# Segment sum of a graph layer with the one-hot as stationary operand in two column groups of TensorE

## The edit

- Aggregation: the one-hot (128 edges x 64 nodes) becomes the stationary operand and `h` (128 edges x 128 features) streams. Even tiles write PSUM partitions 0 to 63, odd tiles 64 to 127, in the same columns; each pair of partition halves holds sums with nodes on partitions.
- ACT copies these 128x128 sums to SBUF (`sums`). A further float32 product with `sums` as stationary operand and `pair` (two 64x64 identities above each other) turns them to features on partitions and joins the two halves. DVE's addition to `aggcnt` waits for that product.
- On PE the further product stands behind the pre-activation products of group j+2, and the second part of the picks of group j+1 moves behind both. `pre_done` becomes one semaphore for each group of the iteration.
- DVE makes `pick` in two portions, two of the five comparisons ahead of the addition to `aggcnt` and three behind it; the addition moves behind the parts of the node stage of steps 0, 2 and 3. ACT's `stage_copy` moves behind `onehot_T`.

```diff
@@ -128,6 +128,8 @@
         cnt_win = sb("cnt_win", [P, NG])
         cnt_use = sb("cnt_use", [P, NG, 2], BF16)
         ident16 = sb("ident16", [P, P], BF16)
+        pair = sb("pair", [P, WIN])
+        sums = [sb(f"sums{r}", [P, D]) for r in range(SUMS)]
         dstb = sb("dstb", [P, NG, GT * P], I32)
         win = sb("win", [P, NG, D])
         gath = sb("gath", [P, NG, GT, D])
...
@@ -572,9 +577,16 @@
                 nc.scalar.activation(idx[:, j, :], src_i[:, bass.ds(i * TILES + (TILES + j * GT), GT)],
                                      ACT.Copy).then_inc(idx_ready, 1)
 
+            def keep_sums(i, j):
+
+                act.wait_ge(agg_done, i * NG + (j + 1))
+                if not (first(i) and j < SUMS):
+                    act.wait_ge(shift_done, i * NG + (j + 1 - SUMS))
+                nc.scalar.activation(sums[j % SUMS][:, :], pagg[j % SUMS][:, 0:D], ACT.Copy).then_inc(sums_kept, 1)
+
             def silu(i, j):
                 if first(i):
-                    act.wait_ge(pre_done, j + 1)
+                    act.wait_ge(pre_done[j], 1)
                 else:
                     act.wait_ge(sum_done, i * NG + (j + 1 - NG))
                     act.wait_ge(agg_done, i * NG + (j + 1 - NG))
...
@@ -590,6 +602,8 @@
                 for j in range(NG):
                     if not (isinstance(i, int) and (i in (0, FINAL) or i == 1 and j == 0)):
                         next_idx(i, j)
+                    if near(i, j, -1):
+                        keep_sums(*near(i, j, -1))
                     if isinstance(i, int) and i == FINAL and j == CLOSE:
                         act.wait_ge(added, i * NG + CLOSE)
                         stage_copy(*in_turn(closed(i)))
...
@@ -597,13 +611,13 @@
                         silu(i, j)
                         break
                     silu(i, j)
-                    if j == CLOSE and closed(i) is not None:
-                        act.wait_ge(added, i * NG + CLOSE)
-                        stage_copy(*in_turn(closed(i)))
                     if first(i) and j == NG - 1:
                         next_idx(1, 0)
                     if near(i, j, 3) and not first(near(i, j, 3)[0]):
                         onehot_T(*near(i, j, 3))
+                    if j == CLOSE and closed(i) is not None:
+                        act.wait_ge(added, i * NG + CLOSE)
+                        stage_copy(*in_turn(closed(i)))
                     if j == 3 and closed(i) is not None:
                         stage_xg(*in_turn(closed(i)))
                     if j == 0 and closed(i, 1) is not None:
...
@@ -728,14 +743,16 @@
                 for c in range(GT):
                     mm = nc.tensor.matmul(pre[j][:, c * D:(c + 1) * D], lhsT=lhs[:, j, c * P:(c + 1) * P],
                                           rhs=win[:, j, :], start=True, stop=not (c == PC and j in PICKED))
-                if j in PICKED:
-                    if isinstance(i, int) and i == 1:
-                        for k in range(PIECES):
-                            pe.wait_ge(part_ready[k], 1)
-                    pe.wait_ge(pick_ready[PICKED.index(j)], i)
-                    picked_rows(j, 0, HALF)
-                else:
-                    mm.then_inc(pre_done, 1)
+                if not (j in PICKED):
+                    mm.then_inc(pre_done[j], 1)
+
+            def open_picks(i, j):
+
+                if isinstance(i, int) and i == 1:
+                    for k in range(PIECES):
+                        pe.wait_ge(part_ready[k], 1)
+                pe.wait_ge(pick_ready[PICKED.index(j)], i)
+                picked_rows(j, 0, HALF)
 
             def picked_rows(j, lo, hi):
 
...
@@ -780,14 +797,21 @@
                 if not (first(i) and j < SUMS):
                     pe.wait_ge(added, i * NG + (j + 1 - SUMS))
                 for c in range(GT):
-                    nc.tensor.matmul(pagg[j % SUMS][:, 0:WIN], lhsT=h[:, j, c, :], rhs=onehot[:, j, c, :],
-                                     start=(c == 0), stop=(c == GT - 1))
+                    half_of = (c % 2) * WIN
+                    nc.tensor.matmul(pagg[j % SUMS][half_of:half_of + WIN, 0:D], lhsT=onehot[:, j, c, :],
+                                     rhs=h[:, j, c, :], start=(c < 2), stop=(c >= 2))
                 pe.wait_ge(cnt_kept, i * NG + (j + 1))
                 for k in range(2):
-                    mm = nc.tensor.matmul(pagg[j % SUMS][:, WIN:2 * WIN],
+                    mm = nc.tensor.matmul(pagg[j % SUMS][:, D + WIN:D + 2 * WIN],
                                           lhsT=cnt_use[DE:P, j, k:k + 1].to_broadcast([WIN, P]),
                                           rhs=ident16[DE:P, DE:P], start=(k == 0), stop=(k == 1))
                 mm.then_inc(agg_done, 1)
+
+            def shift_sums(i, j):
+
+                pe.wait_ge(sums_kept, i * NG + (j + 1))
+                nc.tensor.matmul(pagg[j % SUMS][:, D:D + WIN], lhsT=sums[j % SUMS][:, :], rhs=pair[:, :],
+                                 start=True, stop=True).then_inc(shift_done, 1)
 
             def body(i):
                 for j in range(NG):
...
@@ -795,16 +819,21 @@
                         agg_products(*near(i, j, -1))
                     if j == 0 and closed(i, 1) is not None:
                         node_agg(*in_turn(closed(i, 1)))
-                    if near(i, j, 1) and (j + 1) % NG in PICKED and not first(near(i, j, 1)[0]):
-                        picked_rows((j + 1) % NG, HALF, NB).then_inc(pre_done, 1)
                     if near(i, j, 2) and not first(near(i, j, 2)[0]):
                         pre_products(*near(i, j, 2))
+                    if near(i, j, -1):
+                        shift_sums(*near(i, j, -1))
+                    if near(i, j, 1) and (j + 1) % NG in PICKED and not first(near(i, j, 1)[0]):
+                        picked_rows((j + 1) % NG, HALF, NB).then_inc(pre_done[(j + 1) % NG], 1)
+                    if near(i, j, 2) and (j + 2) % NG in PICKED and not first(near(i, j, 2)[0]):
+                        open_picks(*near(i, j, 2))
                     if j == 3 and closed(i) is not None:
                         node_x(*in_turn(closed(i)))
                         node_bias(*in_turn(closed(i)))
 
             with pe.If(bad_v == 0):
                 pe.wait_ge(prep, PREP)
+                pe.wait_ge(pair_ready, 1)
                 for j in range(NG):
                     turn_rows(j)
                     if j == 1:
...
@@ -873,6 +903,7 @@
                                     ALU.add).then_inc(prep, 1)
             done(5)
             nc.vector.tensor_copy(ident16[:, :], ident[:, :]).then_inc(prep, 1)
+            nc.vector.tensor_tensor(pair[:, :], ident[:, 0:WIN], ident[:, WIN:P], ALU.add).then_inc(pair_ready, 1)
             nc.vector.memset(biasw[:, :], 0.0).then_inc(prep, 1)
             for s in range(NS):
                 nc.vector.memset(cblk[s][:, :], 0.0).then_inc(prep, 1)
...
@@ -1070,30 +1101,31 @@
 
             def add_rows(i, j):
 
-                dve.wait_ge(pre_done, i * NG + (j + 1))
+                dve.wait_ge(pre_done[j], i + 1)
                 dve.wait_ge(gath_in[j], gathered(i, j))
                 z = pre[j][:, 0:gathers(j) * D].rearrange("p (c f) -> p c f", f=D)
                 nc.vector.tensor_tensor(z, z, gath[:, j, 0:gathers(j), :], ALU.add).then_inc(sum_done, 1)
 
-            def pick_sources(i, j):
+            def pick_sources(i, j, lo, hi):
 
 
                 q = PICKED.index(j)
                 dve.wait_ge(srcb_in[q], i * 16)
-                for b0 in range(0, NB, SPAN):
+                for b0 in range(lo, hi, SPAN):
                     pk = nc.vector.tensor_tensor(pick[q][:, b0:b0 + SPAN, :],
                                                  srcb[q][:, :].rearrange("p (a e) -> p a e", a=1)
                                                  .to_broadcast([P, SPAN, P]), node_ids[:, b0:b0 + SPAN, :],
                                                  ALU.is_equal)
-                pk.then_inc(pick_ready[q], 1)
+                if hi == NB:
+                    pk.then_inc(pick_ready[q], 1)
 
             def add_window(i, j, base):
 
-                dve.wait_ge(agg_done, i * NG + (j + 1))
+                dve.wait_ge(shift_done, i * NG + (j + 1))
                 if not (first(i) and j == 0):
                     dve.wait_ge(added, i * NG + j)
                 w = aggcnt[:, :, bass.ds(base, WIN)]
-                nc.vector.tensor_tensor(w, w, pagg[j % SUMS][:, 0:2 * WIN]
+                nc.vector.tensor_tensor(w, w, pagg[j % SUMS][:, D:D + 2 * WIN]
                                         .rearrange("p (a w) -> p a w", w=WIN), ALU.add).then_inc(added, 1)
 
             def norm_pair(b):
...
@@ -1115,25 +1147,28 @@
                         base = load_base(dve, *back)
                     if near(i, j, 1):
                         prepare(*near(i, j, 1))
-                    if back:
-                        add_window(*back, base)
                     if first(i) and j == 0:
```

(28 more changed lines are left out.)

## The program it belongs to

```python
# x (3125, 128), src and dst (53125,), dst sorted, edge_attr_64 (53125, 64); all float32
msg_in = concatenate([x[src], x[dst], edge_features], axis=-1)
messages = silu(msg_in @ W1 + b1) @ W2 + b2
aggregated = segment_sum(messages, dst, num_segments=3125)
count = segment_sum(ones(E), dst, num_segments=3125)
aggregated = aggregated / clip(count, 1.0)[:, None]
gate_in = concatenate([x, aggregated], axis=-1)
gate = sigmoid(gate_in @ Wg + bg)
transform = tanh(gate_in @ Wt + bt)
updated = gate * x + (1.0 - gate) * transform
normed = layernorm(updated) * gamma + beta
out = layernorm(x + normed)
```

## The kernel as it stood

| | |
|---|---|
| time, median of 3 runs | 521.21 us (520.07 to 522.27) |
| profiled execution, own time | 519.81 us |
| its span | 518.0 us |
| mean granted PE clock over the span | 0.984 of full speed |
| PE busy | 486.8 us, 94% |
| PE weight load busy | 461.5 us, 89% |
| DVE busy | 408.8 us, 79% |
| POOL busy | 355.0 us, 69% |
| ACT busy | 309.1 us, 60% |
| chain that ended last, share of PE | 88% |

### Its profile

The page is one execution under the profiler, slowest core; times in us unless marked ns, Lnnn a source line. Parts: engine busy times, 40 slices in busy tenths (PEclk is TensorE's granted clock), DMA queues, the critical chain, the costliest instruction groups (busy, mean ns, idle before and its releaser), DMA issues.

```text
span 518.0 us, 19288 instructions
## 1 busy us (share of the span) xinstructions
PE 486.8 (94%) x5946; PEld 461.5 (89%) x5946; DVE 408.8 (79%) x1297; ACT 309.1 (60%) x806; POOL 355.0 (69%) x372
## 2 busy tenths in 40 slices
PE   5877999999999999999999999999999999999960
PEld 5866999999999999999999999999999999999950
DVE  8764475877888888888888888888888888788876
ACT  3646566667466566656666665666666566666520
POOL 5685767777767777777777777777777777777400
PEclk9998999999999999999999999999999999999995
DMA  7955354554644454554445545444554554454300
GB/s 225 310 155 159 98 127 128 133 131 123 151 117 129 128 138 122 129 147 123 127 126 141 137 120 144 126 124 123 142 135 122 140 136 119 120 158 118 85 7 14
DMA packets 64599, 67.80 MB, mean 131 GB/s; under 512 B 20102, under 2 KB 44637, under 8 KB 64573
## 3 DMA queue, kind: packets, MB, share of 16 engines
q1 hardware_dynamic: 47453, 40.04, 27.5%
q0 software_dynamic: 11712, 24.01, 19.0%
q10 hardware_dynamic: 5408, 3.42, 2.4%
HBM read 62.53 MB, written 4.89 MB: 130 GB/s over the span
## 4 chain that ended last, share of the span: by engine, by line
PE 88%; DMA 4%; DVE 4%; SPq 2%; issue 1%; ACT 0%; DVEq 0%
PE pre L744 41%; PE pre L729 20%; PE pagg L783 17%; PE pagg L787 3%; PE pna L719 3%; DMA w1d<-in_W 2%; PE pnx L701 2%; DMA win<-pdst_d 1%; DMA src_d<-src 1%; PE pre L671 1%; SPq L365 1%; PE pnx L708 0%; PE pre L772 0%; DVE yst L1013 0%; DVE ysq L1011 0%
## 5 line engine op out<-in xcount | busy, mean ns | idle before, releaser
L463 POOL DMA_INDIRECT gath<-psrc_d,idx x350 | 338.8, 968 | 123.3 <-issue 88.5
L744 PE MATMUL pre<-parts,pick 128*128 128x128 bf16 x3750 | 226.0, 219 | 0.0
L744 PEld LDWEIGHTS pre<-parts,pick 128*128 128x128 bf16 x3750 | 215.7, 98 | 5.2
L581 ACT ACTIVATE h<-pre 128x512 f32<-128x512 f32 x104 | 61.7, 593 | 146.6 <-DVE pre L1076 142.3
L729 PE MATMUL pre<-win,lhs 128*128 128x128 f32 x800 | 114.3, 286 | 2.9 <-issue 2.9
L783 PE MATMUL pagg<-onehot,h 128*128 128x64 f32 x832 | 109.0, 274 | 0.7 <-issue 0.7
L1084 DVE TENSOR_TENSOR pick<-srcb,node_ids 128x640 bf16<-128x640 uint16 x250 | 107.2, 493 | 0.7
L783 PEld LDWEIGHTS pagg<-onehot,h 128*128 128x128 f32 x832 | 101.9, 193 | 3.6 <-issue 2.5
L729 PEld LDWEIGHTS pre<-win,lhs 128*128 128x128 f32 x800 | 97.7, 193 | 5.5 <-issue 3.0
L1076 DVE TENSOR_TENSOR pre<-pre,gath 128x512 f32<-128x512 f32 x100 | 62.7, 627 | 18.8 <-PE pre L744 10.4
L563 ACT ACTIVATE lhs<-dstb,base_col 64x512 f32<-64x512 int32 x104 | 74.0, 711 | 5.1 <-DMA lhs<-in_efT 4.5
(11 more groups left out here) (134 smaller groups left out, 341.7 us busy)
## 6 DMA issues: line engine op xcount, KB each, us to landing
dstb<-in_dst_flat SPq DMA_DIRECT2D x100, 128.0 KB
lhs<-in_efT SPq DMA_DIRECT2D x100, 128.0 KB
gath<-psrc_d,idx POOLq DMA_INDIRECT x350
win<-pdst_d SPq DMA_DIRECT2D x104, 32.0 KB
srcb<-src_d SPq DMA_DIRECT2D x50, 32.0 KB
xT_blk<-in_xT SPq DMA_DIRECT2D x25, 64.0 KB, 2.1
x_all<-in_x SPq DMA_DIRECT2D x25, 64.0 KB, 4.4
xT_all<-in_xT SPq DMA_DIRECT2D x6, 256.0 KB, 5.6
```

The lines of the kernel that those rows point to most:

```text
L463: nc.gpsimd.indirect_dma_start(out=gath[:, j, c, :], out_offset=None, in_=psrc_d, in_offset=bass.IndirectOffsetOnAxis(ap=idx[:, j, c:c + 1 ...
L581: nc.scalar.activation(h[:, j, :, :], pre[j][:, :].rearrange("p (c f) -> p c f", f=D), ACT.Silu).then_inc(h_ready, 1)
L744: mm = nc.tensor.matmul(pre[j][:, PC * D:(PC + 1) * D], lhsT=pick[PICKED.index(j)][:, b, :], rhs=parts[:, k, b, :], start=False, stop=(b = ...
```

## Measured

The edit cost 6.6% of the run time.

| | before | after |
|---|---|---|
| time, median | 521.74 us (520.07 to 522.66, 4 runs) | 555.37 us (552.48 to 556.23, 4 runs) |
| ratio after / before | | 1.0662, 95% interval 1.0629 to 1.0695 |
| span of the profiled execution | 518.0 us | 554.3 us |
| mean granted PE clock | 0.984 | 0.958 |
| PE busy | 486.8 us, 94% | 489.3 us, 88% |

What follows compares the result with a forecast made beforehand. PE was taken to bound the kernel; 0.33 us saved a group in the aggregation, less 0.22 and 0.03 us for the turning product, net 0.08 us 104 times, 8 us, gave 513 us, range 504 to 534 us.

Steps and rivals of the forecast that it cites:

- Step 1: Whole kernel: PE works without a gap, 18.0 us per four-group iteration; a change counts by the PE time it alters.
- Step 2: DVE and ACT: both have room for the copy of the sums and the new order, so no cost was put down.
- Step 3: Aggregation on PE: eight passes overlap across column groups, 0.55 us for 0.89 us, gaining 0.33 us a group; exchanging operands alone wins nothing.
- Step 4: Turning product on PE: two passes with 128-column weights add 0.22 us, its wait about 0.03 us.
- Step 5: Sum over PE's aggregation and turning product: net 0.08 us less, 104 times, 8 us in all.
- Step 6: Aggregation on PE, strongest counter-case: no overlap, turning product adds 0.25 us x 104 = 26 us, 547 us; slower given 0.34.

## Review

### Why the prediction was wrong: PE's work shrank as forecast, but the new order closed a loop with DVE

The prediction was 513 us with a range of 504 to 534 us, and the kernel took 555.37 us, against 521.74 us before.

**The main cause.** PE waits in each iteration for a result that the change moved back in DVE's order. The change puts DVE's three operations on the counts of a closed block (`cblk`) behind the output moments and two comparisons, and the last picks of group 1 on PE behind the pre-activations and the turning product. A product of PE at the end of each iteration (the bias product) reads `cblk`. In the changed kernel PE waits 1.07 us for it in an iteration, with 0.39 us until the next aggregation is under way, and in eight of 23 iterations its granted clock then falls from 1.00 to 0.50, which makes the pre-activation products take 1.71 us in place of 0.89 us. With DVE's addition and counts put back ahead of moments and comparisons in that one step, and nothing else, the changed kernel took 516.01 us, 0.991 of the kernel before. With DVE left as changed and PE's bias product put behind one aggregation, it took 519.15 us. The changed order without any column group took 562.84 us, and the same with the counts put first 523.23 us. So all of the loss, and more, comes with the order, most of it with the place of the counts; the column groups give part of it back. No run had the counts late with PE's order left as before, so how much of the loss needs both stays open.

**Why a wait of a us does not pass.** The path is a loop. DVE starts on group 1 when PE has done its last pick; it then needs 13.8 us until `cblk` is there (228.75 to 242.53 us), busy for 11.5 us of them and with no gap above 0.4 us; PE stands at the bias product, and from there it has an aggregation, the node product, the pre-activations, the turning product and the picks of group 1 to do, 5.4 us at full clock, before DVE can go on. That is 19.15 us an iteration, against 18.04 us before, whatever the rest of PE's work is. The two parts of the loss were measured: 1.1 us in each of 20 iterations is 22 us, and half clock in eight of them, at 1.65 us each (5.53 us, 303.10 to 308.63 us, for node product, pre-activations, turning product and picks, against 3.87 us for the same in the kernel with the counts put first), is 13 us. Together that is 35 us; the profiled span grew by 36.3 us.

**Step 1, "PE sets the time, and a change counts by what it adds to PE": right before, not after.** It held for the kernel before, where the chain was PE's without a gap. It was used for the changed kernel without a look at whether the new order keeps the gap-free chain.

**Step 2, "DVE and ACT have room for the new order": this step failed.** It stood there without a row and put the cost of the new order at nothing; all that speaks for it before is the share of busy time, 79% and 60%. Room on average is not slack at a point. In the kernel before the last operation on the counts ended at 265.99 us and the weight load of the product that reads them began 0.35 us later (266.34 us); the change puts two comparisons and the moments with their waits ahead of it. The two rows stood in the timeline of the kernel before and would have told it: 1.4 us more (298.78 to 300.21 us in the changed kernel's timeline) against 0.35 us of slack. ACT did have the room: its copy takes 0.28 us and delayed PE by 1.5 us in the whole run.

**Step 3, the aggregation: right in mechanism, near in size.** It was estimated that eight float32 passes in two column groups take five slots, 0.55 us in place of 0.89 us. They took 0.59 us. With all four tiles in one column group they took 1.02 us, so that it is the overlap that shortens them. By this, the Trainium skill's page "TensorEngine Tiling (Array Packing)", section "Key Properties", is borne out, where it says that different tiles can load weights and multiply in parallel. The same run contradicts one part of the step, that exchanging the operands alone changes nothing: without overlap the exchanged form took 1.02 us where the old one took 0.89 us.

**Step 4, the turning product: over-sized.** 0.25 us were put down (0.22 us for two passes, 0.03 us for a wait), and 0.17 us measured. PE waited 1.5 us for ACT's copies in the whole run, 0.01 us a group.

**Step 5, the sum, 0.08 us a group and 8 us in all: near in size once the wait is away, though its terms were off.** By the spacings the gain is 0.30 - 0.17 = 0.13 us in three groups of four; in the one behind the bias product it is none, since a gap of 0.27 us and eight passes of 0.66 us stand there against 1.10 us without column groups, and the turning product takes the rest. That is 0.39 us an iteration, 10 us in 26. With the same order and the counts first, the kernel with the column groups stands at 0.9911 of the kernel before and the one without at 1.0089, 1.8% or 9 us apart. Against the kernel before only 0.9% are left, as the rest of the new order costs about as much. In the changed kernel only one aggregation and one turning product of four lie on the loop: its full-clock iteration is 19.15 us against 19.43 us with the changed order alone. So even of this gain a quarter of the groups counts.

**Step 6, the way to the other side: the wrong one.** "No overlap at all, 547 us" was named as the strongest. The overlap was there in every group, and the time was still above that figure. That the kernel was slower bears out nothing of that reasoning. The price was too low as well: with the counts put first and all tiles in one column group the kernel took 577.82 us, with 1.02 us for the eight passes and 0.36 us for the turning product from 64 partitions.

### What to carry to other kernels

When a change moves operations of a second engine, look up for each result that the bound engine reads how long before its reader it is ready; compare that slack with what is moved ahead of it, and leave the average busy share aside. Where the bound engine waits for another engine in each iteration, and that engine could only start on its work when the bound engine had given it a result, the two form a loop, and its length is the iteration: savings on the bound engine outside the loop then do nothing. Reorder and re-tile in separate steps, since the one can hide what the other is worth, here 42 us lost against 9 us won.

### What the runs showed of the hardware

- Float32 passes in two column groups run beside each other: eight passes that stream 128 columns took 0.59 us, and 1.02 us in one column group. The second is also more than the 0.89 us of eight passes with 128-column weights and 64 streamed columns in the kernel before. Why one column group alone is the slowest was not tried.
- One weight load of 64 float32 columns shows as 0.137 us (median in the changed kernel), one of 128 columns as 0.192 us (kernel before). The Trainium skill, "TensorE: Matmul & The Clock Gate", section "LDWEIGHTS (loading the stationary operand)", has the cost go by the columns; the shorter load agrees with that in direction, though it is not half as long here. Eight of the short loads together cover 0.42 us in two column groups and 0.85 us in one, which points to loads of different column groups that run beside each other too. Shorter loads alone won nothing: with one column group the kernel was the slowest of all.
- The float32 turning product with 64 partitions of weights, between products with 128, took 0.36 us, and the one from 128 partitions 0.17 us. Fewer rows were no cheaper; why they cost more was not tried.
- PE's granted clock fell from 1.00 to 0.50 behind a wait of 1.07 us with 0.39 us more, in eight iterations and not in others, and with the changed order alone behind 0.68 us with 0.39 us more, in nine. With 0.5 us of waiting in an iteration, in the kernel with the bias product behind one aggregation, the clock stood at 1.00 in every stretch of 36 us between 100 and 496 us.
